# Layer norm, first projection and first adjacency pass of a four-layer graph network: input in five parts, projections inside the pass, masks held back at its start

### What is the reference?

```python
h = jnp.maximum(_layernorm(x, axis=-1), 0.0)
# layer 0
A_prime = a * A;  diagonal += (1.0 - a)
out_degree = A_prime.sum(axis=1)
x0 = inv_deg[:, None] * A_prime @ h
x = x + relu(x0 @ W.T + b)
# layer 2 also needs, from the same adj:
_, topk_idx = jax.lax.top_k(adj, 32)
```

### What does the change do?

x comes in five parts: 2, 2, 4, 4 and 4 units. Squares of x go to the buffer G (SQ0) and no longer to D, where the keys lie, so GpSimd's constants no longer wait for the layer norm (`pass_ready` is gone). Only units 0 and 1 are projected ahead of the pass. Unit u = 2 to 15 is turned after `add_pair` of an odd K and projected after `add_pair` of the next even K, through the one PSUM tile psX for both products; `add_pair` in the first group waits for the unit that it needs. ScalarE's part of a unit stands behind `copy_pair` and the mask of the same K. Parts 3 and 4 are squared, and parts 2, 3 and 4 rooted, by ScalarE in the iterations K = 0 to 5 of the pass. No masks are issued at K = 6 to 8 and two each at K = 9 to 11. VectorE looks at the prefix of the first piece between the parts and tells that by a semaphore of its own.

```diff
         SQ = D[:, 0:N].rearrange("p (t f) -> p t f", f=P)
+        SQ0 = G
         def slots(first, count):
...
         s_ident = sem("s_ident")
-        x_loaded = [sem(f"x_loaded{c}") for c in range(4)]
+        x_loaded = [sem(f"x_loaded{c}") for c in range(5)]
         x_centred = sem("x_centred")
         x_squared = sem("x_squared")
+        prefix_seen = sem("prefix_seen")
         h0_ready = sem("h0_ready")
...
         piece_loaded = [sem(f"piece_loaded{i}") for i in range(SLOTS)]
-        pass_ready = sem("pass_ready")
         pair_transposed = sem("pair_transposed")
...
         LOADS = 8 * 16
-        QUARTERS = 4
-        QUARTER = [slice(c * NT // QUARTERS, (c + 1) * NT // QUARTERS) for c in range(QUARTERS)]
-        PER_QUARTER = NG // QUARTERS
+        PARTS_IN = [(0, 2), (2, 4), (4, 8), (8, 12), (12, 16)]
+        ROWS_IN = [slice(first * TPG, end * TPG) for first, end in PARTS_IN]
+        AHEAD = 2
+
+        def part_of(u):
+            return [n for n, (first, end) in enumerate(PARTS_IN) if first <= u < end][0]
         HALF = [slice(0, NT // 2), slice(NT // 2, NT)]
...
         def _(sp):
-            for c, rows in enumerate(QUARTER):
+            for c, rows in enumerate(ROWS_IN):
                 sp.dma_start(X[:, rows, :], x_v[:, rows, :]).then_inc(x_loaded[c], 16)
...
                     if (n - SLOTS) % NPC == 0:
-                        sp.wait_ge(scanned, 2 * (n - SLOTS) + 1)
+                        sp.wait_ge(prefix_seen, (n - SLOTS) // NPC + 1)
                 sp.dma_start(pieces[n % SLOTS], adj_v[n // NPC, n % NPC, :, :, :]).then_inc(piece_loaded[n % SLOTS], 16)
...
             pool.wait_ge(extra_constants, 4)
-            pool.wait_ge(pass_ready, 1)
             pool.memset(ones, 1.0).then_inc(pick_constants, 1)
...
             def turn_h0(u):
-                if u % PER_QUARTER == 0:
-                    pe.wait_ge(h0_ready, u // PER_QUARTER + 1)
-                if u >= 2:
-                    pe.wait_ge(h0_copied, u - 1)
+                pe.wait_ge(h0_ready, part_of(u) + 1)
+                if u:
+                    pe.wait_ge(h0_taken, u)
                 for r in range(TPG):
-                    last = nc.tensor.transpose(psT[u % 2][:, r * P:(r + 1) * P], H[:, u * TPG + r, :], ident[:, :])
+                    last = nc.tensor.transpose(psX[:, r * P:(r + 1) * P], H[:, u * TPG + r, :], ident[:, :])
                 last.then_inc(h0_turned, 1)
...
                 pe.wait_ge(h0_copied, u + 1)
-                if u >= 2:
-                    pe.wait_ge(h0_taken, u - 1)
                 for r in range(TPG):
-                    last = nc.tensor.matmul((psX, psY)[u % 2][:, r * P:(r + 1) * P], HT[:, u % 2, r * P:(r + 1) * P],
+                    last = nc.tensor.matmul(psX[:, r * P:(r + 1) * P], HT[:, u % 2, r * P:(r + 1) * P],
                                             W[0][:, :], start=True, stop=True)
                 last.then_inc(h0_out, 1)
-
-            def first_rows():
-                for c in range(QUARTERS):
-                    first = c * PER_QUARTER
-                    turn_h0(first)
-                    for u in range(first, first + PER_QUARTER):
-                        if u + 1 < first + PER_QUARTER:
-                            turn_h0(u + 1)
-                        if u == 0:
-                            pe.wait_ge(weights_copied, 2)
-                        project_h0(u)
             def turn_pair(K):
...
                 pe.wait_ge(pair_copied, K + 1)
+                if g == 0:
+                    pe.wait_ge(h0_taken, k // 2 + 1)
                 if g and k == 0:
...
             def adjacency_pass():
-                pe.wait_ge(h0_copied, NG)
                 turn_pair(0)
-                pe.wait_ge(h0_taken, NG)
                 for K in range(PAIRS):
...
                     add_pair(K)
+                    if K % 2 and AHEAD + K // 2 < NG:
+                        turn_h0(AHEAD + K // 2)
+                    if K % 2 == 0 and 0 < K // 2 and AHEAD + K // 2 - 1 < NG:
+                        project_h0(AHEAD + K // 2 - 1)
                     for b, (first, end) in enumerate(PREPS[:-1]):
...
             pe.sem_inc(sums_added, 2)
-            first_rows()
+            pe.wait_ge(weights_copied, 2)
+            for u in range(AHEAD):
+                turn_h0(u)
+                project_h0(u)
             adjacency_pass()
...
                     act.wait_ge(h0_out, u - 1)
-                nc.scalar.activation(HT[:, u % 2, :], psT[u % 2][:, 0:GROUP], ACT.Copy).then_inc(h0_copied, 1)
+                nc.scalar.activation(HT[:, u % 2, :], psX[:, :], ACT.Copy).then_inc(h0_copied, 1)
             def take_h0(u):
...
                 nc.scalar.activation(H[:, u * TPG:(u + 1) * TPG, :],
-                                     (psX, psY)[u % 2][:, :].rearrange("p (r f) -> p r f", f=P), ACT.Copy)\
-                    .then_inc(h0_taken, 1)
-
-            def first_rows(c):
-                first = c * PER_QUARTER
-                copy_h0(first)
-                for u in range(first, first + PER_QUARTER):
-                    if u + 1 < first + PER_QUARTER:
-                        copy_h0(u + 1)
-                    take_h0(u)
+                                     psX[:, :].rearrange("p (r f) -> p r f", f=P), ACT.Copy).then_inc(h0_taken, 1)
             def square_rows(c):
                 act.wait_ge(x_centred, c + 1)
-                nc.scalar.activation(SQ[:, QUARTER[c], :], H[:, QUARTER[c], :], ACT.Square).then_inc(x_squared, 1)
+                nc.scalar.activation(SQ0[:, ROWS_IN[c], :], H[:, ROWS_IN[c], :], ACT.Square).then_inc(x_squared, 1)
             def root_rows(c):
-                job(sm[:, 1, QUARTER[c]], sm[:, 0, QUARTER[c]], ACT.Sqrt)
+                job(sm[:, 1, ROWS_IN[c]], sm[:, 0, ROWS_IN[c]], ACT.Sqrt)
             def copy_pair(K):
...
             def adjacency_pass():
-                prep = iter(())
+                prep, masks_left = iter(()), iter(range(PAIRS))
+                LN_AT = {0: [(square_rows, 3)], 1: [(root_rows, 2)], 2: [(square_rows, 4)], 3: [(root_rows, 3)],
+                         5: [(root_rows, 4)]}
+                HELD, LATER = 6, 3
                 for K in range(PAIRS):
...
                     copy_pair(K)
-                    mask(K)
+                    if K in LN_AT:
+                        for what, c in LN_AT[K]:
+                            what(c)
+                    masks = 1 if K < HELD or K >= HELD + 2 * LATER else 0 if K < HELD + LATER else 2
+                    for _ in range(masks):
+                        mask(next(masks_left))
+                    if K % 2 and AHEAD + K // 2 < NG:
+                        copy_h0(AHEAD + K // 2)
+                    if K % 2 == 0 and 0 < K // 2 and AHEAD + K // 2 - 1 < NG:
+                        take_h0(AHEAD + K // 2 - 1)
                     if g and k == 0:
...
             square_rows(2)
-            first_rows(0)
+            for u in range(AHEAD):
+                copy_h0(u)
+                take_h0(u)
             root_rows(1)
-            square_rows(3)
-            first_rows(1)
-            root_rows(2)
-            first_rows(2)
-            root_rows(3)
-            first_rows(3)
-            act.wait_ge(h0_taken, NG)
             adjacency_pass()
...
             def centre_rows(c):
-                rows = QUARTER[c]
+                rows = ROWS_IN[c]
                 dve.wait_ge(x_loaded[c], 16)
...
                 link(v.tensor_scalar(S(0, rows), S(0, rows), -1.0 / P, None, ALU.mult))
-                v.tensor_tensor(H[:, rows, :], X[:, rows, :], by_row(S(0, rows), NT // QUARTERS), ALU.add)\
+                v.tensor_tensor(H[:, rows, :], X[:, rows, :], by_row(S(0, rows), rows.stop - rows.start), ALU.add)\
                     .then_inc(x_centred, 1)
             def spread_rows(c):
-                rows = QUARTER[c]
+                rows = ROWS_IN[c]
                 dve.wait_ge(x_squared, c + 1)
-                link(v.tensor_reduce(S(0, rows), SQ[:, rows, :], AX.X, ALU.add))
+                link(v.tensor_reduce(S(0, rows), SQ0[:, rows, :], AX.X, ALU.add))
                 link(v.tensor_scalar(S(0, rows), S(0, rows), 1.0 / P, LN_EPS, ALU.mult, ALU.add))
...
             def clip_rows(c):
-                rows = QUARTER[c]
+                rows = ROWS_IN[c]
                 dve.wait_ge(from_act, c + 1)
...
                 link(v.reciprocal(S(1, rows), S(1, rows)))
-                v.scalar_tensor_tensor(H[:, rows, :], H[:, rows, :], 0.0, by_row(S(1, rows), NT // QUARTERS),
+                v.scalar_tensor_tensor(H[:, rows, :], H[:, rows, :], 0.0, by_row(S(1, rows), rows.stop - rows.start),
                                        ALU.max, ALU.mult).then_inc(h0_ready, 1)
...
                 link(v.tensor_tensor(G[:, ts, :], G[:, ts, :], by_row(T(7), n), ALU.mult), tell=g_ready)
+            def see_prefix(g):
+                n = g * NPC
+                dve.wait_ge(piece_loaded[n % SLOTS], 16 * (n // SLOTS + 1))
```

(19 more changed lines are left out.)

### What did one profiled run look like?

The page is one execution under the profiler, slowest core; times in us unless marked ns, Lnnn a source line. Parts: engine busy times, 40 slices in busy tenths (PEclk is TensorE's granted clock), DMA queues, the critical chain, the costliest instruction groups (busy, mean ns, idle before and its releaser), DMA issues.

```text
span 3673.9 us, 75229 instructions
## 1 busy us (share of the span) xinstructions
PE 3346.1 (91%) x29444; PEld 3327.0 (91%) x29444; DVE 2545.9 (69%) x5573; ACT 1600.3 (44%) x3064; POOL 2279.4 (62%) x2023
## 2 busy tenths in 40 slices
PE   5999999999999999999999999960699999899895
PEld 5999999998999999999999999960699999899894
DVE  5688788789789788530247557554878787878767
ACT  4776877877777777421331223221212121212124
POOL 2998998998998999300065554525765757556300
PEclk9999999999999999999999999985799999999997
DMA  4999999999999999888899999961688989789781
GB/s 156 389 392 380 361 373 369 369 374 363 375 378 359 381 377 389 318 281 290 292 335 334 326 329 332 330 240 40 208 313 307 337 306 337 278 303 338 267 291 57
DMA packets 399762, 1155.14 MB, mean 314 GB/s; under 512 B 36701, under 2 KB 54046, under 8 KB 399454
## 3 DMA queue, kind: packets, MB, share of 16 engines
q1 hardware_dynamic: 358544, 1082.21, 80.1%
q0 software_dynamic: 31360, 64.29, 5.9%
q10 hardware_dynamic: 9550, 4.69, 0.4%
HBM read 874.19 MB, written 276.86 MB: 313 GB/s over the span
## 4 chain that ended last, share of the span: by engine, by line
PE 68%; DVE 21%; issue 3%; POOL 3%; DMA 2%; ACT 2%; DVEq 1%; POOLq 0%; ACTq 0%; SPq 0%
PE psU L599 18%; PE psT L683 18%; PE psT L715 10%; PE psT L587 9%; PE psU L683 6%; DVE agg L1575 4%; DVE HT L1571 3%; PE psU L715 3%; DVE D L1403 2%; DMA adj_turned<-ATS 2%; POOL D L479 2%; DVE GR L1731 1%; DVE W L1575 1%; POOL D L487 1%; DVE agg L1580 1%
## 5 line engine op out<-in xcount | busy, mean ns | idle before, releaser
L479 POOL TENSOR_TENSOR D<-D,iota 128x512 f32<-128x512 f32 x1024 | 1309.4, 1308 | 135.1 <-ACT D L838 113.8
L487 POOL DMA_INDIRECT D<-h_table,idx_own x640 | 624.2, 975 | 775.6 <-issue 512.1
L599 PE MATMUL psU<-HB,ATS 128*128 128x129 f32 x8192 | 1010.6, 277 | 36.8 <-ACT ATS L831 32.9
L599 PEld LDWEIGHTS psU<-HB,ATS 128*128 128x128 f32 x8192 | 962.5, 193 | 44.4 <-ACT ATS L831 37.3
L715 PE MATMUL psT<-ATS,PIECES 128*128 128x129 f32 x6144 | 785.4, 278 | 154.6 <-ACT ATS L998 102.4
L715 PEld LDWEIGHTS psT<-ATS,PIECES 128*128 128x128 f32 x6144 | 739.8, 195 | 159.7 <-issue 147.2
L1403 DVE MAX8 D<-D 128x8 f32<-128x512 f32 x1024 | 643.8, 682 | 262.9 <-POOL D L479 255.2
L683 PE MATMUL psT<-GR,PIECES 128*128 128x129 f32 x6144 | 771.5, 275 | 5.8 <-DMA PIECES<-adj_turned 5.8
L683 PEld LDWEIGHTS psT<-GR,PIECES 128*128 128x128 f32 x6144 | 728.7, 192 | 6.1 <-issue 6.0
L831 ACT ACTIVATE ATS<-psT 128x1024 f32<-128x1024 f32 x512 | 524.1, 1024 | 312.8 <-PE psT L587 222.2
L838 ACT ACTIVATE D<-PIECES 128x1024 f32<-128x1024 f32 x512 | 538.4, 1052 | 0.0
(11 more groups left out here) (389 smaller groups left out, 2707.0 us busy)
## 6 DMA issues: line engine op xcount, KB each, us to landing
PIECES<-adj_turned SPq DMA_DIRECT2D x512, 1024.0 KB
PIECES<-in_adj SPq DMA_DIRECT2D x256, 1024.0 KB
adj_turned<-ATS SPq DMA_DIRECT2D x512, 512.0 KB, 8.0
D<-h_table,idx_own POOLq DMA_INDIRECT x640
h_table<-HB ACTq DMA_DIRECT2D x8, 512.0 KB, 8.6
D<-h_table,idx_pool POOLq DMA_INDIRECT x223
out_x<-X SPq DMA_DIRECT2D x3, 1024.0 KB, 5.1
ATS<-h_table,idx_pool POOLq DMA_INDIRECT x117
```

The source lines that it names most:

```text
L479: pool.tensor_tensor(key, key, iota[:, :], ALU.mult).then_inc(keyed, 1)
L487: pool.indirect_dma_start(slot, None, rows, bass.IndirectOffsetOnAxis(ap=index, axis=0)).then_inc(done, inc)
L599: last = nc.tensor.matmul(sum4(r), AT[K % NAT][:, b * GROUP + r * P:b * GROUP + (r + 1) * P], HB[:, j, :], start=(j == 0 and r % 2 == 0), ...
```

### How fast was the old version?

| | |
|---|---|
| median of 3 runs | 3684.02 us |
| profiled execution | 3675.7 us, span 3673.9 us |
| TensorE matmul busy | 3346.1 us (91%) |
| VectorE, ScalarE, GpSimd busy | 69%, 44%, 62% |
| mean granted TensorE clock | 0.961 of full speed |
| HBM traffic | 1155 MB moved by DMA, mean 314 GB/s |

### Did it help?

New time over old: 1.0045, so close to no change.

The changed kernel takes 3694.64 us (median of 10 runs, 3687.21 to 3699.3), the kernel before 3676.8 us (10 runs, 3671.38 to 3684.13): ratio 1.0045, 95% interval 1.0034 to 1.0057. The change costs 17.8 us. The profiled execution has a span of 3686.8 us against 3673.9 us.

What follows compares the result with a forecast made beforehand. It took TensorE to bound the pass at its start, 2.66 us a pair. 28 us gained at the start against 44 us added by 13 units made 16 us, plus a few for the clock: 3697 us, range 3666 to 3722 us.

Steps and rivals of the forecast that it cites:

- The start is 28 us shorter, with the fourth pair near 52 us: Start of the pass: first add_pair near 30 us instead of 72.59, add_pair(3) near 52 us instead of 80.84, 28 us gained.
- Each unit adds 3.35 us, 1.33 us of work and 2.0 us of waiting: First group, TensorE: 13 units, each 1.33 us of work and two stalls of 1.0 us, 44 us in all.
- The first group ends 16 us later: End of the first 32 pairs, near 158 us before: 28 us gained and 44 us added make it 16 us later.
- A few more microseconds from the clock after gaps: TensorE in the first group: after gaps it has run at clock 0.50, so a few us more are likely.
- The forecast's 77%: TensorE's expected busy share in the first group, where units stand among the pairs: about 77%.
- Nothing behind it gives time back: Everything after the first group: none of the 16 us is recovered there.
- Masks and keys set nothing: Masks and keys in the pass: they have slack and do not limit the time, so no cost.
- The strongest other side, copies hidden behind the matmuls, near 3668 us: Rival, first group: ScalarE's copies hide, only 1.33 us a unit (about 18 us) is added; 10 us or more faster.
- slower by over 0.5%: Whole kernel's time: the outcome slower by over 0.5%, given chance 0.43; within 0.5% had 0.4, faster by over 0.5% 0.17.

### Why was the prediction right?

The change made the kernel 17.8 us slower (3676.8 to 3694.64 us, ratio 1.0045, interval 1.0034 to 1.0057). The forecast was 3697 us, slower. The main cause: in the first group of 32 pairs ScalarE, which works strictly in its own order, has to copy a unit (four tiles of rows, turned or projected) before it may copy the next pair of adjacency blocks, and the unit's product stands on TensorE behind the pair before. So ScalarE waits for TensorE and then TensorE for ScalarE, 2.0 us for each of 13 units. With nothing moved but ScalarE's unit copies, to behind the pair copy, the kernel took 3672.15 us beside 3673.13 us for the kernel before (0.9995, interval 0.9985 to 1.0004): the loss was gone, with the same work in the pass. With the masks also not held back the first group ended 25.9 us earlier than in the changed kernel, 13 times 1.99 us.

Point by point:

- *The start is 28 us shorter, with the fourth pair near 52 us.* It started at 53.18 us, at 80.84 us before: 27.7 us gained. The waits for the layer norm in the first pairs, 5.42 us before the second pair and 2.76 us before the fourth, came with two VectorE operations of 2.29 us a part, as the forecast had it. The chain between these pairs also holds a clip of 3.40 us and two squares of 1.91 us, which the forecast did not name.
- *Each unit adds 3.35 us, 1.33 us of work and 2.0 us of waiting.* Two pairs with a unit took 8.64 us against 5.32 us, 3.32 us more. Without the wait they took 6.65 us, 1.33 us more. Of the 1.0 us before each pair the profile shows 0.73 us as idle. The rest: the turning before the gap lasts 1.04 us, where without a gap the next row starts after 0.87 us, and the pair behind it takes 1.89 us to the next row instead of 1.79 us. With units 2 to 15 left out of the pass, the first group ended 40.3 us earlier.
- *The first group ends 16 us later.* 17.1 us: 157.30 us became 174.40 us. The sum: 13 units of 3.32 us are 43.2 us, less 27.7 us, and about 1.4 us because pair 3 ran at a lower clock (3.46 us, with a mean granted clock of 0.58 from 53.0 to 56.7 us, against 2.05 us).
- *A few more microseconds from the clock after gaps.* This did not come in the steady part: from 60 to 160 us TensorE was busy 83% and the granted clock 1.00. (The forecast's 77% is 6.65 of 8.64 us; the profile counts each row to its end.) The clock was lower only around the two long waits of the start, and of that only the 1.4 us of pair 3 were lost to the group.
- *Nothing behind it gives time back.* The medians agree (17.8 us). In the two profiled executions the lag shrank from 17.1 us at the first group's end to 12.6 us at the first product behind the pass, and was 12.9 us in the span; one execution each doesn't tell whether that is more than scatter.
- *Masks and keys set nothing.* True for the changed kernel: with no masks held back it took 3697.28 us. It is not true at a faster pace: with the copies reordered, holding the masks back cost 3.3 us in the first group, because SyncE stood up to 10.5 us at a load that waits for a mask, and a store behind it was late.
- *The strongest other side, copies hidden behind the matmuls, near 3668 us.* That needed another order of ScalarE's instructions. Built so, the kernel took 0.9995 of the kernel before (3672.15 beside 3673.13 us), and with the masks not held 0.9976 (3668.5 beside 3677.32 us). The 10 us expected of it came, as 8.8 us, only with the masks not held as well.
- *The number itself.* That 3697 us came within 3 us is partly luck. It stands 13 us above the 3684.02 us known then, less than the forecast's own sum of 16 us and a few more. Over 10 runs the kernel before took 3676.8 us, and the change cost 17.8 us; the two differences nearly cancel. The highest chance, 0.43, was on slower by over 0.5%, and the measured 0.45% lies just inside 0.5% (chance 0.4), with an interval that reaches over that bound.

The Trainium skill, page "TensorE: Matmul & The Clock Gate", section "Architectural detail: the array is 16× 32×32, not 1× 128×128", says that ScalarE and VectorE are strict FIFO. The trace agrees: ScalarE idled 3.03 us for a unit's product while a pair that had been turned stood ready to be copied. The Trainium skill, page "ScalarE: Activation LUTs", section "What ACT_TABLE_LOAD costs", gives 186 ns plus 0.833 ns an element for a copy with immediate scale and bias, which would be 1.04 us for a pair, an estimate from that page; the trace has 1.02 us.

The five parts, the other buffer for the squares and the early constants are no cost. With all units projected ahead of the pass, the layer norm's steps in an order that doesn't stall, no masks held, and these three kept, the first pair started at 61.94 us instead of 72.59 us and the kernel took 3665.51 us beside 3677.32 us (0.9961, interval 0.9949 to 0.9973). That is no slower than the pass with the projections inside it, mended (3668.5 us beside the same runs of the kernel before): what was gained came from the shorter start, and putting the projections into the pass brought nothing on top.

Open: with the copies reordered the pass ended 6.8 us earlier than in the kernel before (1503.86 against 1510.64 us, the first product behind it), but the profiled span was shorter by 0.7 us only. What follows the pass took 2163.3 us in the profiled execution of the kernel before and 2169.3 us in this one, and between these in all the others. One execution each doesn't tell whether that is scatter, and which later phase it lies in wasn't tried.

### What carries over to other kernels?

Work moved into a loop to fill an idle start can cost more than its busy time when another engine must serve it in order: count, for each engine of the loop, what stands between a wait and the instruction that the bottleneck needs next. Put the copy that feeds the bottleneck first and the copy of the extra work behind it, one iteration late. A delay that is hidden at one pace (the held masks) shows as soon as the loop gets faster, so try it again after each such mending.

### What did the runs show of the hardware?

VectorE and GpSimd slow each other in the start of the pass. The timeline of the changed kernel, GpSimd's keys and VectorE's clip of a part:

```profile
39.45 7.02 POOL L482 TENSOR_TENSOR D<-D,iota 128x512 f32<-128x512 f32 x4 [24.85 <-ACT D L825]
...
40.71 3.40 DVE L1152 SCALAR_TENSOR_TENSOR HB<-HB,sm 128x2048 f32<-128x2048 f32 x1
...
63.59 2.29 DVE L1152 SCALAR_TENSOR_TENSOR HB<-HB,sm 128x2048 f32<-128x2048 f32 x1
64.29 3.95 POOL L482 TENSOR_TENSOR D<-D,iota 128x512 f32<-128x512 f32 x2 [2.15 <-ACT D L825]
```

In both places the one that starts second takes longer. With keys under way the clip took 3.40 us instead of 2.29 us; with the clip under way, two keys took 3.95 us, where the mean of all 1024 is 1.32 us each. The longest key in the first place took 3.32 us, and 2.72 us in the second. The Trainium skill, page "SBUF — State Buffer", section "SBUF: two separate sides", says that a VectorE operation with two inputs in SBUF and a GpSimd operation that reads SBUF share a pair of ports under an exclusive lock, held for the whole instruction. These rows agree with it.

TensorE held the upper clock (1.00) over 100 us in which it stood idle for 0.73 us before every pair. At the pair behind a wait of 5.42 us the granted clock was 0.50, the lower level (1.2 GHz), and sixteen products took 3.81 us instead of 2.05 us. Behind shorter waits it varied: after 2.76 us a pair took 3.46 us, and in the run with the masks not held back a pair took 2.05 us after a wait of 2.91 us.
